# Cross-attention and a routed expert layer on one core: looped steps written out, with constants in every wait

**Profiler page.** The page is one execution under the profiler, slowest core; times in us unless marked ns, Lnnn a source line. Parts: engine busy times, 40 slices in busy tenths (PEclk is TensorE's granted clock), DMA queues, the critical chain, the costliest instruction groups (busy, mean ns, idle before and its releaser), DMA issues. The chain is left out here.

```text
span 2436.5 us, 50244 instructions
## 1 busy us (share of the span) xinstructions
PE 1978.5 (81%) x17795; PEld 1664.9 (68%) x17795; DVE 1407.7 (58%) x3499; ACT 1155.1 (47%) x2049; POOL 649.8 (27%) x676
## 2 busy tenths in 40 slices
PE   3577867867878678678786888586999999999998
PEld 3456656655666566566665666465899898998997
DVE  6356655655666466566664666454656655655663
ACT  2244434544544355345443454343655546555553
POOL 3023322423333233333432333110221111112122
PEclk8588878988889789798897888786999999999999
DMA  9987866777667767776786667622222223223220
GB/s 245 230 178 153 151 144 153 155 147 142 158 147 146 152 157 151 144 152 156 151 153 142 155 149 126 132 81 69 90 95 101 89 72 121 86 67 122 71 90 32
DMA packets 203689, 320.11 MB, mean 131 GB/s; under 512 B 16966, under 2 KB 185535, under 8 KB 197392
## 3 DMA queue, kind: packets, MB, share of 16 engines
q1 hardware_dynamic: 191248, 286.32, 51.3%
q0 software_dynamic: 12288, 31.48, 5.6%
HBM read 201.04 MB, written 118.00 MB: 131 GB/s over the span
## 5 line engine op out<-in xcount | busy, mean ns | idle before, releaser
L625 DVE TENSOR_REDUCE M<-psS 128x4 f32<-128x512 f32 x512 | 350.4, 687 | 414.7 <-PE psS L1012 401.0
L539 ACT ACTIVATE PT<-psS,group_scale 128x512 f32<-128x512 f32 x512 | 344.1, 696 | 393.8 <-PE psS L995 390.7
L995 PE MATMUL psS<-Qs,Ks 99*128 99x128 bf16 x2048 | 220.9, 236 | 286.1 <-DMA Qs<-Mparts 279.1
L995 PEld LDWEIGHTS psS<-Qs,Ks 99*128 99x128 bf16 x2048 | 154.1, 106 | 331.0 <-issue 224.0
L422 POOL TENSOR_TENSOR parts<-deep,parts 128x512 bf16<-128x512 f32 x128 | 148.5, 1161 | 640.2 <-ACT parts L468 640.2
L1192 POOL DMA_INDIRECT out_dram<-yo,ids x128 | 134.4, 1050 | 634.3 <-DVE yo L1310 603.6
L1227 ACT ACTIVATE hf<-psH,bias 128x512 f32<-128x512 f32 x256 | 176.6, 690 | 263.6 <-PE psH L93 227.8
L91 PE MATMUL psY<-w_high,h_high 128*128 128x256 f32 x1024 | 288.7, 282 | 0.0
L92 PE MATMUL psY<-w_high,h_low 128*128 128x256 f32 x1024 | 286.4, 280 | 0.0
L93 PE MATMUL psY<-w_low,h_high 128*128 128x256 f32 x1024 | 285.9, 279 | 0.0
L1252 DVE TENSOR_TENSOR h_low<-hf,h_high 128x512 fp32r<-128x512 f32 x256 | 177.3, 692 | 149.1 <-ACT h_high L1230 149.1
(11 more groups left out here) (187 smaller groups left out, 4283.6 us busy)
## 6 DMA issues: line engine op xcount, KB each, us to landing
Qs<-qparts_dram SPq DMA_DIRECT2D x192, 256.0 KB, 9.5
qparts_dram<-parts SPq DMA_DIRECT2D x64, 384.0 KB, 5.4
kparts_dram<-parts SPq DMA_DIRECT2D x64, 384.0 KB, 2.8
Ks<-kparts_dram SPq DMA_DIRECT2D x32, 768.0 KB, 19.0
rows_dram<-empty_row SPq DMA_DIRECT2D x16, 1040.0 KB, 16.8
rows<-rows_dram SPq DMA_DIRECT2D x32, 520.0 KB, 3.7
wide<-in_x SPq DMA_DIRECT2D x32, 512.0 KB, 4.2
Ks<-kparts_dram SPq DMA_DIRECT2D x32, 512.0 KB, 20.6
```

The costliest lines, as they stand in the source:

```text
L539: nc.scalar.activation(PT[t % 2][:, 4 * k:4 * k + 4, :], psS2[k % 2][:], ACT.Exp, scale=group_scale[st.par(0)][:, t:t + 1]).then_inc(exp_d ...
L625: nc.vector.tensor_reduce(M[:, t, 4 * k:4 * k + 4], psS1[k % 2][:], AX_X, ALU.max).then_inc(max_done, 1)
L995: last = nc.tensor.matmul(psS2[k % 2][:, i, :], Ks[p][0:r, h, t * S:(t + 1) * S], Qs[p][0:r, h, t * S:(t + 1) * S], start=True, stop=True)
```

**Timings so far.**

| what | value |
|---|---|
| median of three runs | 2430.42 us (2427.57 to 2435.12) |
| profiled execution, span from first to last instruction | 2436.5 us |
| instructions | 50244 |
| busy TensorE matmul / VectorE / ScalarE / GpSimd | 81% / 58% / 47% / 27% |
| mean granted TensorE clock | 0.888 of full |
| DMA, first phase / second phase | about 0.7 / 0.2 busy |
| fetched by the instruction queue q8 | 2.13 MB |

**Reference program.**

```
x = x + xattn(layernorm(x), ctx, mask)
x = x + ffn(layernorm(x))

xattn: q = x @ Wq; k, v = ctx @ Wk, ctx @ Wv      # 16 heads
       out = softmax(q k^T * scale, masked) v; return out @ Wo
ffn:   score = softmax(x @ Wg + bg); gate, idx = max, argmax
       pos = running count of tokens in the chosen expert; keep = pos < cap
       h = relu(buf[expert] @ W1 + b1); y = h @ W2 + b2
       out = where(keep, y[idx, pos] * gate, 0)
```

**Patch.** Both loops go. All steps of both phases are emitted as straight code on every engine, so the counts that semaphores are compared with are constants instead of expressions in the loop's register. The helper that put an empty instruction behind a wait on a register is gone with them (it did nothing for constants). The work, its order, the tiles and the transfers stay as they were.

```diff
-def wait_apart(eng, sem, value):
-    eng.wait_ge(sem, value)
-    if not isinstance(value, int):
-        eng.nop(nofuse=True)
...
-def steps(eng, do, chain=None, first=-3, loop=(1, 13), last=NG):
-
-    start, times = loop
-    for c in range(first, start):
-        do(Step(c))
-    with eng.Fori(0, times) as j:
-        if chain:
-            chain.enter(j)
-        do(Step(start, j))
-        do(Step(start + 1, j))
-        if chain:
-            chain.leave(times)
-    for c in range(start + 2 * times, last + 1):
+def steps(eng, do, first=-3, last=NG):
+
+    for c in range(first, last + 1):
         do(Step(c))
...
         def halves(eng, do, first=-1):
 
-            for c in range(first, 4):
-                do(Half(c))
-            with eng.Fori(0, NH // 4 - 2) as j:
-                for c in range(4):
-                    do(Half(4 + c, j))
-            for c in range(NH - 4, NH):
+            for c in range(first, NH):
                 do(Half(c))
...
-                    wait_apart(sp, mparts_ready, st.n(1, 0, 1))
+                    sp.wait_ge(mparts_ready, st.n(1, 0, 1))
```

More of the change, by code:

```diff
@@ L56, with __init__ @@
 class Step:
-    def __init__(self, c, j=None):
-        self.c, self.j = c, j
+    def __init__(self, c):
+        self.c = c
     def has(self, d, n=NG):
-        return self.j is not None or 0 <= self.c + d < n
+        return 0 <= self.c + d < n
     def n(self, per, d, k=0):
-        const = per * (self.c + d) + k
-        return const if self.j is None else self.j * (2 * per) + const
+        return per * (self.c + d) + k
     def half(self, per, d, k=0):
-        const = per * ((self.c + d) // 2) + k
-        return const if self.j is None else self.j * per + const
+        return per * ((self.c + d) // 2) + k
     def par(self, d):
         return (self.c + d) % 2
-def wait_apart(eng, sem, value):
-    eng.wait_ge(sem, value)
-    if not isinstance(value, int):
-        eng.nop(nofuse=True)
 def matmul_split(nc, out, a, b, first, last):
@@ L96, with __init__ @@
 class Chain:
-    def __init__(self, eng, sem, per_loop=0):
-        self.eng, self.sem, self.n, self.per_loop, self.j = eng, sem, 0, per_loop, None
+    def __init__(self, eng, sem):
+        self.eng, self.sem, self.n = eng, sem, 0
     def mark(self, ins):
@@ L106, in mark, with wait, link @@
         return self.n
[L108 to L123, removed]
-def steps(eng, do, chain=None, first=-3, loop=(1, 13), last=NG):
-    start, times = loop
-    for c in range(first, start):
-        do(Step(c))
-    with eng.Fori(0, times) as j:
-        if chain:
-            chain.enter(j)
-        do(Step(start, j))
-        do(Step(start + 1, j))
-        if chain:
-            chain.leave(times)
-    for c in range(start + 2 * times, last + 1):
+    def wait(self, n):
+        self.eng.wait_ge(self.sem, n)
+    def link(self, ins):
+        self.wait(self.mark(ins))
+def steps(eng, do, first=-3, last=NG):
+    for c in range(first, last + 1):
         do(Step(c))
@@ L302, in _ @@
             sp.dma_start(lg[:, 0:DC, :], io["L0_ffn_Wg"].rearrange("(c p) n -> p c n", p=P)).then_inc(weights_loaded, 16)
-            wait_apart(sp, maskrow_ready, 1)
+            sp.wait_ge(maskrow_ready, 1)
             sp.dma_start(dr["maskrow"], maskrow[:]).then_inc(maskrow_stored, 16)
@@ L312, in _ @@
             sp.dma_start(c_in[1][:], c2d[:, G:2 * G, :]).then_inc(c_loaded[1], 16)
-            wait_apart(sp, empty_ready, 1)
+            sp.wait_ge(empty_ready, 1)
             for i in range(5):
@@ L322, in step @@
                     if not st.has(0):
-                        wait_apart(sp, maskrow_stored, 16)
-                        wait_apart(sp, stack_ones, 2)
-                    wait_apart(sp, parts_stored[p], st.half(64, 1, 64))
+                        sp.wait_ge(maskrow_stored, 16)
+                        sp.wait_ge(stack_ones, 2)
+                    sp.wait_ge(parts_stored[p], st.half(64, 1, 64))
                     if st.has(-1):
-                        wait_apart(sp, s2_done, st.n(4 * G, 0))
+                        sp.wait_ge(s2_done, st.n(4 * G, 0))
                     for i, (a, b) in enumerate(SLOTS):
@@ L333, in step @@
                                      dr["kparts"][p, 0:n].rearrange("a (d h) t -> (a d) h t", h=H)).then_inc(stack_loaded[p], 16)
-                    row = dr["maskrow"].rearrange("(g b) s -> g (b s)", b=G)[st.n(1, 1) if st.j is None else bass.ds(st.n(1, 1), 1)]
-                    row = row.rearrange("(a t) -> a t", a=1) if st.j is None else row
+                    row = dr["maskrow"].rearrange("(g b) s -> g (b s)", b=G)[st.n(1, 1)]
+                    row = row.rearrange("(a t) -> a t", a=1)
                     sp.dma_start(Ks[p][KROWS:KROWS + 1, :, :],
@@ L345, in step @@
                     if st.has(-2):
-                        wait_apart(sp, x1_stored[p], st.half(16, -2, 16))
-                        wait_apart(sp, dispatched[p], st.half(16 * G, -2, 16 * G))
+                        sp.wait_ge(x1_stored[p], st.half(16, -2, 16))
+                        sp.wait_ge(dispatched[p], st.half(16 * G, -2, 16 * G))
                     sp.dma_start(xr[p][:, :, 0:D], x2d[:, bass.ds(st.n(G, 0), G), :]).then_inc(xr_loaded[p], 16)
@@ L350, in step @@
                     p = st.par(-1)
-                    wait_apart(sp, x1_done, st.n(G, 0))
+                    sp.wait_ge(x1_done, st.n(G, 0))
                     sp.dma_start(out_sb[:, bass.ds(st.n(G, -1), G), :], xr[p][:, :, 0:D]).then_inc(x1_stored[p], 16)
-                for i in emptied.get(st.c, ()) if st.j is None else ():
+                for i in emptied.get(st.c, ()):
                     empty_rows(i)
@@ L357, in step @@
                     if st.has(0):
-                        wait_apart(sp, stack_loaded[p], st.half(160, 0, 160))
+                        sp.wait_ge(stack_loaded[p], st.half(160, 0, 160))
                     for i in range(2 * DC):
                         name, c = ("qparts", "kparts")[i // DC], i % DC
-                        wait_apart(sp, low_ready, st.n(2 * DC, 2, i + 1))
+                        sp.wait_ge(low_ready, st.n(2 * DC, 2, i + 1))
                         sp.dma_start(dr[name][p, :, c * P:(c + 1) * P, :].rearrange("a r t -> r a t"),
                                      parts[i // DC][:, c, :, :]).then_inc(parts_stored[p], 16)
-                if st.has(4) and (st.j is not None or st.c > -3):
+                if st.has(4) and st.c > -3:
                     p = st.par(4)
                     if st.has(2):
-                        wait_apart(sp, xn_ready, st.n(1, 2, 1))
-                        wait_apart(sp, cT_done, st.n(2, 2, 2))
+                        sp.wait_ge(xn_ready, st.n(1, 2, 1))
+                        sp.wait_ge(cT_done, st.n(2, 2, 2))
                     sp.dma_start(x_in[p], x2d[:, bass.ds(st.n(G, 4), G), :]).then_inc(x_loaded[p], 16)
                     sp.dma_start(c_in[p][:], c2d[:, bass.ds(st.n(G, 4), G), :]).then_inc(c_loaded[p], 16)
-                if st.c == NG - 2 and st.j is None:
-                    wait_apart(sp, xn_ready, NG)
-                    wait_apart(sp, low_ready, 2 * DC * NG)
+                if st.c == NG - 2:
+                    sp.wait_ge(xn_ready, NG)
+                    sp.wait_ge(low_ready, 2 * DC * NG)
                     sp.dma_start(both["b1in"][:], io["L0_ffn_b1"].rearrange("e (m p) -> (e m) p", p=P)).then_inc(both["b1_loaded"], 16)
@@ L380, in _ @@
             for p in range(2):
-                wait_apart(sp, x1_stored[p], 16 * NG // 2)
-                wait_apart(sp, dispatched[p], 16 * G * NG // 2)
+                sp.wait_ge(x1_stored[p], 16 * NG // 2)
+                sp.wait_ge(dispatched[p], 16 * G * NG // 2)
         def ones_under_products(eng, stack):
@@ L398, in _ @@
                            allow_small_or_imprecise_dtypes=True).then_inc(pool_const, 1)
-            wait_apart(pool, pool_const, 7)
+            pool.wait_ge(pool_const, 7)
             nc.gpsimd.affine_select(out=ident[:], in_=ident[:], compare_op=ALU.not_equal, fill=1.0, base=0,
@@ L404, in _ @@
                                     pattern=[[-1, P]], channel_multiplier=1).then_inc(pool_const2, 1)
-            wait_apart(pool, pool_const2, 2)
+            pool.wait_ge(pool_const2, 2)
             ones_under_products(nc.gpsimd, Qs[1]).then_inc(pool_const2, 1)
-            wait_apart(pool, pool_const2, 3)
-            chain = Chain(pool, pool_chain, per_loop=6)
+            pool.wait_ge(pool_const2, 3)
+            chain = Chain(pool, pool_chain)
             def step(st):
@@ L412, in step @@
                     p = st.par(-1)
-                    wait_apart(pool, stats2, st.n(1, 0))
+                    pool.wait_ge(stats2, st.n(1, 0))
                     n = chain.mark(nc.gpsimd.tensor_scalar(var2[:], ag2[:, :, 1], EPS, None, ALU.add))
                     nc.gpsimd.tensor_copy(xr[p][:, :, D + 2], ag2[:, :, 0])
-                    chain.wait(n, apart=True)
+                    chain.wait(n)
```

(48 more changed lines are left out.)

**After the run.** Slower: a run takes 0.64% more time than it did.

Written out, the kernel takes 2445.55 us (median of 8 runs, 2442.12 to 2453.84); the kernel before takes 2433.78 us beside it (8 runs). The medians differ by 11.8 us (0.48%). The recorded ratio, which is not the quotient of these two medians, is 1.0064, with a 95% interval of 1.0041 to 1.0086: slower, by an amount between 10 and 21 us of 2434.

The account below looks back on a forecast made before the run. The prediction took the first phase to be bound by a ring of scores, stack loads and Mparts rows, not instruction overhead or TensorE. 2430 us plus 17 us lost over 26 steps, second phase unchanged, gave 2447 us, range 2428 to 2458.

Parts of the forecast that it names:

- a ring of DMA and scores: First phase: scores end, stack loads issue, Mparts rows land behind them, next scores start; TensorE waits 30 times, 279 us.
- the removed 77.6 us: First phase, ten loop jumps: TensorE stalls of about 7.8 us lie inside the DMA wait, so removing them gains nothing.
- constants and missing empty instructions: Written-out steps: their effect is already in the 49.51 us measured per written-out step, so no separate term.
- the second phase changes nothing: Second phase: TensorE is busy 400.00 of 400 us at full clock across the loop's jumps, so no change.
- the 17 us for the 26 steps: First phase: 26 looped steps of 48.85 us become like written-out ones of 49.51 us, losing 26 x 0.66 us.
- 2430 us: Whole kernel: the starting time to which the forecast added its 17 us loss.
- The way to the other side: First phase: stall not hidden, up to a quarter of 77.6 us returns, 2411 us; faster by over 0.3% given 0.12.

**Why the prediction was right.**

The prediction was that written-out code would be slower, 2447 us, because the loop's stalls were hidden in a DMA wait and even helped. The kernel measured 2445.55 us against 2433.78 us before, with a ratio of 1.0064 (1.0041 to 1.0086).

The main cause is TensorE's clock at the start of the scores in the first phase. In each step TensorE does projections, then waits for two short rows (Mparts) that are loaded behind 3 MB of query and key stacks, and then does the scores. In ten of the twelve jumps back of the loop TensorE stood still, 77.6 us in all. A stalled step did its projections later, came from them to the scores with a gap of at most 2.65 us, and did the scores in 21.03 us on average. The other steps idled some 11 to 13 us right before the scores, started them at the lower clock and needed 23.17 us (the granted clock over the scores was 0.83 in such a step and 1.00 in the stalled step behind it). Without the loop all steps are of the second kind (23.18 us). Two runs show it from both sides. With 96 throwaway transposes ahead of the scores in each step of the written-out kernel, the scores took 20.68 us and the kernel 2388.75 us. With nothing added but a wait of about 8 us at the start of each step, so that the idle time lay before the projections, they took 20.82 us and the kernel 2394.35 us, 51 us less than the written-out kernel without that wait.

Point by point:

- That the step is a ring of DMA and scores (the scores end, the stack loads are issued, the rows land behind them, the next scores start), and that removing the stall brings the rows no earlier: it held to within half a microsecond. From the stack loads to the rows it was 26.48 us with the stall, 26.55 us without, and 26.02 us in the written-out kernel; with the first phase alone looped it was 26.59 us with and 26.11 us without. The two rows are 16 KB each, but they are issued behind 3 MB of stacks, and issuing them 10 us sooner (8.22 instead of 18.03 us after the stack loads) landed them no more than that half microsecond sooner.
- That the removed 77.6 us would not come back: it held. TensorE's wait for those rows rose from 279.1 to 375.5 us, by 96.4 us, more than the stalls were.
- That constants and missing empty instructions bring nothing of their own: no effect of their own shows. Looped steps without a stall can be laid beside the three written-out steps behind the loop in the same execution: 49.72 against 49.51 us in the kernel before, 49.08 against 49.32 us with the first phase alone looped, so the sign changes. A kernel with loops but without those instructions was not run.
- That the second phase changes nothing: with the first phase looped and the second written out, the time was that of the kernel before (2433.21 against 2433.93 us).
- The term that was mis-sized is the 17 us for the 26 steps. It took 49.51 us for a written-out step, from three at the end of the loop; the 26 steps measured 49.23 us (1280.0 us in all), 9.9 us more than in the loop in the two profiles. The medians of the timed runs rose by 11.8 us; the recorded ratio gives 10 to 21 us, so the 17 us lies inside its interval. Three steps are few: they took 49.09, 49.73 and 49.70 us. The profiled execution of the kernel before also had DMA parts longer than the other four profiles (26.5 us against 26.0 to 26.3 us over steps 2 to 26); why is not shown.
- That 2447 us came within 2 us of the measured median is partly luck: the sum started from 2430 us, 3.8 us below the later median of the kernel before, and the 17 us were 5 us more than the medians rose, so the two misses nearly cancel.
- The way to the other side that it named, a stall that is not hidden and up to a quarter of it given back, did not come about: stalls of 8 us put into every step made the kernel faster, not slower.

The stall does not always help to the full. One stalled step began its scores after 2.62 us of idle time at the full clock (0.40 us for four matmuls), and yet its scores took as long as in a step without a stall; two more of the ten took 21.8 and 22.0 us, and with the first phase alone looped two of nine took 23.3 and 23.4 us. The first one's stretch in the kernel before (stretch, length, busy us of PE, PEld, DVE, ACT, POOL, granted clock, DMA share, GB/s):

```profile
557.85:581.08 23.23, 22.76 (x280) 18.03 (x280) 16.57 (x46) 14.78 (x27) 9.55 (x9) 0.85 0.48 154
```

The granted clock was 0.85 over those scores against 1.00 in the other stretches of 20.5 us: there the clock fell just after they had begun (0.56 over their first 2.76 us and 0.50 over the next 3 us).

In the written-out kernel every step pays: with 10.5 us or more of idle time before them, the scores of each of its steps 2 to 26 began at the lower clock (0.61 us for the first four). The Trainium skill, "TensorE: Matmul & The Clock Gate", section "HAM oscillation — how this bites in real kernels", describes the pattern as matmul bursts between DMA waits, where each burst after a wait starts at the lower clock and the cost is paid at every one. The trace agrees: the scores took 23.18 us in these steps on average and 20.68 us with the gap filled by transposes.

**What to carry to other kernels.**

A stall that lies inside a longer wait cost nothing here, and taking it away only lengthened the wait; ask first which wait ends last in the stage, and whether what it waits for would come sooner. Where TensorE has a fixed idle time in each step, place it ahead of work that does not set the step's length, so that this work runs right up to the work that does, or fill it: here a wait at the start of the step (2394 us) or throwaway transposes in the gap (2389 us) beat both the looped and the written-out kernel. Two steps with the same matmuls and different lengths are worth laying beside each other, with the granted clock, before the code between them is changed.

**What the runs showed of the hardware.**

- A jump back of this loop, of two steps with some 1,600 matmuls and weight loads on TensorE, left TensorE idle for 7 to 10 us in ten of twelve turns, with no cause named among the waits; written-out code of the same work never did. The packets of the instruction queue q8 point to one. In each of the ten turns two packets of 16 KB were moved between 2 and 11 us after the stack loads were issued, and TensorE started 1.7 to 2.1 us after the second had ended; in the two turns without a stall, and in all looped steps that no jump precedes, no packet began in the first 13 us. The nine stalls with the first phase alone looped show the same (1.7 to 2.3 us). So the stall looks like code that is fetched while the stack loads fill the queues. It is not proven: the profile names no engine for these packets, and no run moved the loads away from the jump.
- The loops saved little fetching in the first phase: in steps 1 to 26 the two instruction queues together moved 1.60 MB with the loop and 1.68 MB without. Over the whole run they moved 2.32 MB for 50,244 executed instructions and 2.85 MB for 44,655. The Trainium skill, "Advanced Engine Details and Errata", section "ISA Cache", speaks of cache lines of 16 KB for instructions; the 130 packets of q8 for 2.13 MB are 16.4 KB each, which agrees, while those of q14 are smaller (66 for 0.54 MB). That the turn did not fit into the cache was not tried.
- An added wait made the kernel faster by 2.1% (2445.55 to 2394.35 us), and 2,976 added matmuls by 2.3% (to 2388.75 us).
